# GpSimd's part of an attention and mixture-of-experts kernel: down-weight sums, row numbers and scatters placed anew

### What does this kernel compute?

```python
x = x + xattn(layernorm(x), ctx, mask)       # softmax(x ctx^T / sqrt(512)) ctx
x = x + ffn(layernorm(x), G, gate_w, up_w, down_w, lora_A, lora_B)
# ffn: scores = softmax(x G); value, indices = top_k(scores, 2); w = value at indices
# gated = silu(x gate_w[e]) * (x up_w[e])                  for the two experts e of a token
# out = sum_e w_e * (gated @ down_w[e] + (x lora_A[e]) @ lora_B[e])
```

### What does the change do?

The 16 sums stand at ticks 7, 9, 11, 15, ... 63 in place of 11, 15, ... 55, 58, 59, 62, 63. Where such a tick ends a group of four, GpSimd does its sum a tick later (the last one at tick 64). The loads follow, no longer always six steps ahead, on four semaphores in turn. GpSimd writes the row numbers in VectorE's place. After the sweep the last group's norms and differences stand between its left-over scatters, and from the third of these on two dependent 128x2 products (`rest`) stand behind each scatter, up to block 43.

```diff
--- before.py
+++ after.py
@@ -74,8 +74,11 @@
 
 WARM = 44, 12
 
-SUMS_AT = sorted([*range(TB * 2 + 3, B, TB), B - 6, B - 2])
+SUMS_AT = [TB + 3, TB * 2 + 1, *range(TB * 2 + 3, B, TB)]
 assert len(SUMS_AT) == 2 * E
+RESTED = 44
+ADDED_AT = [t + 1 if t % TB == TB - 1 else t for t in SUMS_AT]
+WEIGHTS_AT = [max(t - 6, TB + 1 + i) for i, t in enumerate(SUMS_AT)]
 TICKS = 2 * NQ + 3
 TALLY, EARLY_TABLE = TB * BA + 4, TB * BA + 10
 RANKED, SHARED, PACE, TABLE, SKIP = 1, 5, 3, 27, 34
@@ -128,7 +131,7 @@
         ident = const_sb[:, IDENT:IDENT + P]
         before, after, ones, tile_of = sb("before", [P], BF16), sb("after", [P], BF16), sb("ones", [P], BF16), sb("tile_of", [B], BF16)
         base = sb("base", [2 * E], BF16)
-        nhalf = sb("nhalf", [2, TB])
+        nhalf, pause = sb("nhalf", [2, TB]), sb("pause", [2, 2])
         pad, zeros = sb("pad", [ZW]), sb("zeros", [S])
         t1 = sb("t1", [2, KG])
         z_own = sb("z_own", [RO, ZW])
@@ -186,10 +189,10 @@
 
         x_loaded = [sem(f"x_loaded{i}") for i in range(RX)]
         cc_loaded = [sem(f"cc_loaded{i}") for i in range(RC)]
-        const_loaded, g_loaded, wg_loaded, dn_loaded, dn_hi_ready, dn_low_left, dn_ready = map(
-            sem, ("const_loaded", "g_loaded", "wg_loaded", "dn_loaded", "dn_hi_ready", "dn_low_left", "dn_ready"))
-        mask_loaded = sem("mask_loaded")
-        set_up, ones_set, pad_set, before_ready = sem("set_up"), sem("ones_set"), sem("pad_set"), sem("before_ready")
+        const_loaded, g_loaded, wg_loaded, dn_hi_ready, dn_low_left, dn_ready = map(
+            sem, ("const_loaded", "g_loaded", "wg_loaded", "dn_hi_ready", "dn_low_left", "dn_ready"))
+        mask_loaded, dn_loaded = sem("mask_loaded"), [sem(f"dn_loaded{i}") for i in range(4)]
+        rested, set_up, ones_set, pad_set, before_ready = sem("rested"), sem("set_up"), sem("ones_set"), sem("pad_set"), sem("before_ready")
         st1_done, mv1_ready, early_step, norm_step, xn_ready = map(sem, ("st1_done", "mv1_ready", "early_step", "norm_step", "xn_ready"))
         x_stats, x1_stats, moment, x_scale_ready, x_norm_ready = map(sem, ("x_stats", "x1_stats", "moment", "x_scale_ready", "x_norm_ready"))
         xT_done, xnT_ready, scores_done = map(sem, ("xT_done", "xnT_ready", "scores_done"))
@@ -297,9 +300,9 @@
                     if n == 10:
                         sp.wait_ge(pad_set, 2)
                     sp.dma_start(x1_rows[at:at + P, :], pad[:, D:ZW]).then_inc(padded[0], 16)
-                if n + 6 in SUMS_AT:
-                    i = SUMS_AT.index(n + 6)
-                    sp.dma_start(dn_part(i).bitcast(F32), dn[:, i % 2, i // 2, :]).then_inc(dn_loaded, 16)
+                if n in WEIGHTS_AT:
+                    i = WEIGHTS_AT.index(n)
+                    sp.dma_start(dn_part(i).bitcast(F32), dn[:, i % 2, i // 2, :]).then_inc(dn_loaded[i % 4], 16)
 
             def load_block(q):
                 k, at = divmod(q, NQ)
@@ -607,7 +610,7 @@
 
             def down_hi(i):
 
-                act.wait_ge(dn_loaded, 16 * (i + 1))
+                act.wait_ge(dn_loaded[i % 4], 16 * (i // 4 + 1))
                 if i >= 2:
                     act.wait_ge(dn_ready, i - 1)
                 act.activation(dn_hi[:, i % 2, :].bitcast(F32R), dn_part(i).bitcast(F32), ACT.Copy, scale=const_sb[:, SIGN:SIGN + 1]).then_inc(dn_hi_ready, 1)
@@ -870,10 +873,6 @@
                 dve.scalar_tensor_tensor(out=xe[:, own, W1:W2 + 1:2], in0=lexp[:, :, E:E + 2], scalar=0.5,
                                          in1=linv[:].rearrange("p (b o) -> p b o", o=1).broadcast_to([P, TB, 2]),
                                          op0=ALU.mult, op1=ALU.mult).then_inc(weight_ready, 1)
-
-            def number(m):
-
-                dve.tensor_scalar(xe[:, slots_of(m), TOKEN].bitcast(I32), const_sb[:, IDS:IDS + TB], float(TB * P * m), None, ALU.add).then_inc(token_ready, 1)
 
             def centre_g():
                 dve.wait_ge(mean_done, 1)
@@ -1046,7 +1045,6 @@
                     locate_place((t - 8) // TB)
                 if in_sweep(t, 9) and (t - 9) % TB == 0:
                     weigh_inverse((t - 9) // TB)
-                    number((t - 9) // TB)
                 if in_sweep(t, 3) and j is None:
                     stats_x1(t - 3)
                 if t == TALLY + 1:
@@ -1178,7 +1176,6 @@
                     locate_row(NB - 1)
                 if t == SHARED:
                     weigh_sum(NB - 1)
-                    number(NB - 1)
                     weigh_inverse(NB - 1)
                     weigh_row(NB - 1)
                 if t == SHARED + PACE:
@@ -1241,6 +1238,11 @@
                 pool.wait_ge(norm_step, 3 * m + 2)
                 pool.tensor_tensor(xe[:, own, SHIFT], neg[:, 1, :], xe[:, own, RSTD], ALU.mult).then_inc(norm_step, 1)
 
+            def number(m):
+
+                own = slice(TB * m % RE, TB * m % RE + TB)
+                pool.tensor_scalar(xe[:, own, TOKEN].bitcast(I32), const_sb[:, IDS:IDS + TB], float(TB * P * m), None, ALU.add).then_inc(token_ready, 1)
+
             def gaps(m):
                 mine = top[:, m % 2, :, :]
                 own = slice(TB * m % RE, TB * m % RE + TB)
@@ -1271,6 +1273,14 @@
                 pool.indirect_dma_start(out=x1_rows[:, :], out_offset=rows_at(row, ROW1), in_=row, in_offset=None,
                                         bounds_check=ROWS - 1, oob_is_err=False).then_inc(x1_scattered[m % (RE // TB)], 16)
 
+            def rest(i):
+
+                if i >= 1:
+                    pool.wait_ge(rested, 2 * i)
+                pool.tensor_tensor(pause[:, 1, :], pause[:, 0, :], pause[:, 0, :], ALU.mult).then_inc(rested, 1)
+                pool.wait_ge(rested, 2 * i + 1)
+                pool.tensor_tensor(pause[:, 0, :], pause[:, 1, :], pause[:, 1, :], ALU.mult).then_inc(rested, 1)
+
             def down_parts(i):
 
                 pool.wait_ge(dn_low_left, i + 1)
@@ -1288,9 +1298,10 @@
 
             pool.memset(ones[:], 1.0).then_inc(ones_set, 1)
             pool.memset(nhalf[:], -0.5).then_inc(set_up, 1)
+            pool.memset(pause[:], 1.0).then_inc(set_up, 1)
             pool.memset(avg, 1.0 / D).then_inc(avg_set, 1)
             pool.memset(pad[:], 0.0).then_inc(pad_set, 1)
-            pool.wait_ge(set_up, 1)
+            pool.wait_ge(set_up, 2)
             for i in range(len(early)):
                 early_norms(i)
             pool.wait_ge(pad_set, 1)
@@ -1298,6 +1309,8 @@
             pool.tensor_scalar(after[:], const_sb[:, BEFORE:BEFORE + P], -1.0, 1.0, ALU.mult, ALU.add).then_inc(after_set, 1)
             pool.tensor_scalar(pad[:, D + ROW2:D + TOKEN + 1].bitcast(I32), const_sb[:, PART:PART + 1].broadcast_to([P, 2]), float(ROWS), None, ALU.add).then_inc(pad_set, 1)
             for t in range(SWEEP):
+                if in_sweep(t, 9) and (t - 9) % TB == 0:
+                    number((t - 9) // TB)
                 if in_sweep(t, 10):
 
                     pool.wait_ge(x1_ready, min(t - 2, B))
@@ -1309,17 +1322,26 @@
                 if in_sweep(t, 7) and (t - 7) % TB == 0:
                     gaps((t - 7) // TB)
                     turn_gaps((t - 7) // TB)
-                if t in SUMS_AT:
-                    down_parts(SUMS_AT.index(t))
-            for n in range(SWEEP - 10, B - TB):
-                scatter_x1(n)
+                if t in ADDED_AT:
+                    down_parts(ADDED_AT.index(t))
+            last = range(SWEEP - 10, B - TB)
+            scatter_x1(last[0])
             norms(NB - 1)
+            scatter_x1(last[1])
             gaps(NB - 1)
             turn_gaps(NB - 1)
+            number(NB - 1)
+            rests = iter(range(RESTED + 2 * TB))
+            for n in last[2:]:
+                scatter_x1(n)
+                rest(next(rests))
             for q in range(2 * NQ):
                 scatter_block(q)
+                if q < RESTED:
+                    rest(next(rests))
                 if q % 3 == 2 and q // 3 in range(TB):
                     scatter_x1(B - TB + q // 3)
+                    rest(next(rests))
 
 
 def kernel(x, ctx_2048, mask_BxS2_bk0, L0_ffn_G, L0_ffn_gate_w, L0_ffn_up_w, L0_ffn_down_w, L0_ffn_lora_A, L0_ffn_lora_B):
```

### What did one profiled run look like?

The page is one execution under the profiler, slowest core; times in us unless marked ns, Lnnn a source line. Parts: engine busy times, 40 slices in busy tenths (PEclk is TensorE's granted clock), DMA queues, the critical chain, the costliest instruction groups (busy, mean ns, idle before and its releaser), DMA issues.

```text
span 530.9 us, 16151 instructions
## 1 busy us (share of the span) xinstructions
PE 500.1 (94%) x4040; PEld 439.5 (83%) x4040; DVE 470.0 (89%) x1883; ACT 343.9 (65%) x927; POOL 281.7 (53%) x381
## 2 busy tenths in 40 slices
PE   7999999999999997789899999999999999999894
PEld 6887888888887876678788899888999999999782
DVE  5999999999999996468898899898999999999785
ACT  4787887778887886465677778777444444444341
POOL 4236776677776676544443444444454454445434
PEclk9999999999999999798999999999999999999988
DMA  8999999999999999999988999968999999999822
GB/s 318 394 327 350 406 391 391 408 406 389 407 402 400 385 279 329 389 329 361 359 310 301 374 384 373 337 236 296 414 412 417 416 416 416 415 415 414 322 81 80
DMA packets 65607, 189.10 MB, mean 356 GB/s; under 512 B 9582, under 2 KB 9710, under 8 KB 65520
## 3 DMA queue, kind: packets, MB, share of 16 engines
q1 hardware_dynamic: 44352, 120.20, 60.9%
q0 software_dynamic: 20800, 67.65, 32.3%
q10 hardware_dynamic: 368, 0.22, 0.1%
HBM read 114.04 MB, written 78.73 MB: 363 GB/s over the span
## 4 chain that ended last, share of the span: by engine, by line
PE 79%; DVE 6%; issue 5%; ACT 1%; POOL 1%; POOLq 0%; DVEq 0%
PE rd L519 13%; PE bank L519 12%; PE bank L497 11%; PE bank L370 7%; PE rd L535 7%; PE rd L536 6%; PE rd L383 5%; PE rd L410 4%; PE bank L349 4%; PE rd L411 4%; PE rd L526 3%; PE rd L390 1%; DVE xe L797 1%; PE bank L403 1%; DVE z_own L1163 1%
## 5 line engine op out<-in xcount | busy, mean ns | idle before, releaser
L674 ACT COPY hT<-bank 128x512 f32<-128x512 f32 x140 | 82.0, 586 | 57.0 <-PE bank L497 54.6
L1271 POOL DMA_INDIRECT x_rows<-xe x64 | 64.5, 1009 | 44.4 <-DVE xe L797 26.8
L519 PE MATMUL rd<-wg_sb,hT 128*128 x560 | 82.6, 292 | 0.0
L519 PE MATMUL bank<-wg_sb,hT 128*128 x560 | 81.4, 289 | 0.4 <-issue 0.4
L370 PE MATMUL bank<-cc_sb,xnT 128*128 128x136 f32 x512 | 80.1, 286 | 0.0
L519 PEld LDWEIGHTS rd<-wg_sb,hT 128*128 128x128 f32 x560 | 75.1, 196 | 0.1
L519 PEld LDWEIGHTS bank<-wg_sb,hT 128*128 128x128 f32 x560 | 73.5, 192 | 0.7 <-issue 0.6
L535 PE MATMUL rd<-dn_a,ggT_a 128*128 x140 | 67.6, 483 | 4.0 <-issue 2.1
L370 PEld LDWEIGHTS bank<-cc_sb,xnT 128*128 128x128 f32 x512 | 68.4, 191 | 0.3
L1286 POOL DMA_INDIRECT out_x<-z_shared x41 | 40.0, 976 | 42.8 <-issue 34.0
L1163 DVE SCALAR_TENSOR_TENSOR z_shared<-rd,z_shared 128x512 f32<-128x512 f32 x77 | 57.7, 749 | 1.9 <-PE rd L536 0.2
(11 more groups left out here) (171 smaller groups left out, 1188.2 us busy)
## 6 DMA issues: line engine op xcount, KB each, us to landing
cc_sb<-in_cc SPq DMA_DIRECT2D x64, 532.0 KB
z_shared<-z_rows SPq DMA_DIRECT2D x41, 516.0 KB
x_sb<-in_x SPq DMA_DIRECT2D x64, 256.0 KB
z_own<-z_rows SPq DMA_DIRECT2D x29, 516.0 KB
z_shared<-x_rows SPq DMA_DIRECT2D x36, 260.0 KB
z_own<-x_rows SPq DMA_DIRECT2D x34, 260.0 KB
z_rows<-pad SPq DMA_DIRECT2D x8, 516.0 KB
wg_sb<-in_wg SPq DMA_DIRECT2D x8, 288.0 KB
```

What stands on the lines that cost most here:

```text
L519: mm = pe.matmul(gu_ps[q % 2][:, 0:GU], hT[:, q % 2, k, :], wg_flat[:, bass.ds(at + k * GU, GU)], start=(k == 0), stop=(k == KD - 1))
L674: act.copy(hT[:, q % 2, :, :], hT_ps[q % 2][:].rearrange("p (k s) -> p k s", k=KD)).then_inc(hT_ready, 1)
L1271: pool.indirect_dma_start(out=x1_rows[:, :], out_offset=rows_at(row, ROW1), in_=row, in_offset=None, bounds_check=ROWS - 1, oob_is_err=Fal ...
```

### How long did it take before?

| what | value |
|---|---|
| time, median of 3 runs | 533.33 us (532.49 to 533.64) |
| time of the profiled execution, and its span | 532.69 us, 530.9 us |
| TensorE busy | 500.1 us (94%) |
| VectorE busy | 470.0 us (89%) |
| ScalarE busy | 343.9 us (65%) |
| GpSimd busy | 281.7 us (53%) |
| DRAM traffic | 189.10 MB, mean 356 GB/s |
| chain that ended last | PE 79%, DVE 6%, issue 5%, ACT 1%, POOL 1% |

### What did the forecast say?

The prediction took TensorE and VectorE as almost full inside the sweep, GpSimd's own work as no bound, and the passage between the loops as where the change acts. 1 + 0.5 + 1 - 0.5 = 2 us gave 531.3 us, range 526.0 to 535.0.

### What happened to the run time?

The kernel now needs 1.5% less time.

The changed kernel took 525.34 us (523.86 to 528.89, 10 runs) beside 533.49 us (531.76 to 536.73, 10 runs) for the kernel before: ratio 0.9847, 95% interval 0.9816 to 0.9878, 8.2 us faster. On a second chip it was 525.14 beside 532.34 us, ratio 0.9868 (0.9837 to 0.9898). The kernel before is itself 528.5 us on a third chip, so runs from different chips are compared by their ratios to it. The profiled execution took 524.55 us, its span is 522.8 us.

A forecast was written before the change was run, and what follows sets the result against it.

The forecast's parts named there:

- the products were priced at nothing: Behind the scatters: small products, about 0.4 us, fit beside 0.92 us idle; 21 block buffers cover a lag; counted as nothing.
- The guess: Between the loops: a 4.06 us stretch waiting for nothing shown was taken for something delayed behind the scatters' full transfers.
- spreading the scatters: Between the loops: spreading left-over scatters takes 0 to 3 us off the 4.06 us and some clock loss; counted 1 us.
- the emptier last ticks: End of the sweep: ScalarE's 0.66 us wait and one or two 0.72 us passes go; some 1 us gained.
- Row numbers: 0.5 us was counted: VectorE loses 16 row numbers of 0.14 us, 2.2 us at most; 0.5 us counted because TensorE is as full beside it.
- the early loads and the late last sum: Two parts loaded earlier crowd the first loop's buffer filling; last 1.27 us sum comes a tick later; 0.5 us lost.
- the strongest counter-case: Second loop's start: last sum or early loads hold TensorE up, low clock lasts longer, 535.5 us; slower by over 0.2%: 0.26.

### Why the prediction missed the size

The forecast was 531.3 us, 2 us faster, with a range of 526 to 535; it came to 525.3, 8.2 us faster, below the range.

**The main cause: rows of scatters.** Where GpSimd issues three or more scatters about 1.3 us apart, TensorE, VectorE and ScalarE stand for microseconds, and TensorE's clock often falls to its lower level (1.2 GHz) behind it (granted clock 0.71 from 220 to 230 us in the kernel before). The kernel before has such rows at 198 us (three), 211 us (six) and 232 us (three, where late batches' scatters squeeze in between the first blocks'). The change breaks these three: the last seven batches with the passage between the loops went from 34.4 to 29.9 us, blocks 0 to 14 from 37.8 to 30.9 us. That rows cause the stall was shown by making one on purpose in a quiet stretch of the changed kernel: scatters were held back, which cost nothing while it lasted, and then issued eight in a row. TensorE was then busy for 5.89 of 10 us and ScalarE for 1.07, and twenty blocks took 49.4 us in place of 40.0.

**What rows do not cover.** A pair with room behind it does no harm in the first loop: the kernel before has one in nearly every four batches, and its batches 8 to 56 take 149.7 us, the changed kernel's, without them, 149.8. But in the second loop, in the kernel without the products, a pair followed by two more scatters after 1.6 to 1.7 and 1.9 us goes with a block that is 0.7 to 0.9 us longer; the three such places are about half of the 4.9 us that its blocks 0 to 14 lose. From which distance on scatters do no harm is not shown.

**The step that failed: the products were priced at nothing.** The prediction said that the two small products behind each scatter, 0.4 us in all, fit into GpSimd's idle time and that the 21 block buffers cover a lag, and took that for no effect. They did not fit: a scatter with products behind it is followed by the next after 2.0 us where it was 1.28, so a pair of products takes 0.7 us, and GpSimd fell up to 7.9 us behind. The buffers did cover that. But the products' worth lies in this very spacing, for which the sum had no term. With the products alone left out, blocks 0 to 14 took 35.8 us; in the five profiles that have them, 30.6 to 31.7: some 5 us. What they cost was missed too. When they end at block 43, GpSimd, still 5.0 us behind, catches up in a row of five: blocks 43 to 56 take 31.4 to 33.0 us in place of 27.1 to 28.0. With the products faded out, three of four kept up to block 69, that loss was gone, and the kernel took 0.9802 of the time before (0.9761 to 0.9844). By the measured ratios the products bring 3 to 4 us on balance: without them the kernel took 0.9926 of the time before, some 4 us less, and with them 0.9847 and 0.9868. The rest of the miss is that the change without the products gave 4 us where 2 were counted.

**Right in place, short in size: the passage.** The guess was that something is delayed there behind the scatters' transfers, and 1 us was counted for spreading the scatters, with 1 us more for the emptier last ticks. From batch 56 to block 0 the two gave 4.5 us. The sums and row numbers alone gave 2.8 us of it (31.6 us), the order and the products alone 3.6 (30.8 us): they overlap, though profiles of one and the same program differ by 1.5 us here. The sums' part is in part the same cause, since the row of three at 198 us directly follows the crowded sums of ticks 58 and 59; with the old sums put back, batches 58 to 60 took 9.0 us, with the new ones 6.7. How much of that is the row and how much ScalarE's passes was not taken apart. That the transfers are what holds the others up is not borne out: in the row made on purpose they were as full as before it (DMA share 1.02 and 1.03).

**Row numbers: 0.5 us was counted, none is seen.** Batches 8 to 56 take the same time to 0.1 us before and after.

**The cost was too low.** Counted were 0.5 us for the early loads and the late last sum. Batch 56 ends 0.9 to 2.1 us later in all kernels with the early loads, and batch 8 is late already (42.0 to 43.2 us, with the old loads 41.2 and 41.5). The last sum ends at 211.7 us, before at 210.8, and the strongest counter-case, a later start of the second loop, did not happen: block 0 is done at 222.8 us, before at 225.2.

**What stays open.** Apart, the sums with the row numbers gave a ratio of 0.9922, order with products 0.9910, and all together 0.9847 and 0.9868, so the halves nearly add up. What the products bring on balance is less sure: in the single profiles their gain and their loss are both about 5 us, while the ratios with and without them, not all from the same chip, differ by 3 to 4 us. And 2 us of the gain lie behind block 110, where no operation is changed: all kernels have a row of four scatters near 495 us. Behind it the clock fell in the profile before (0.76 from 503 to 508 us) and in that of the sums and row numbers alone, the two that need 23.1 us from block 130 on; in the six others it stayed at 1.00 there and they need 21.3 to 21.9. So these 1.6 us may be luck.

### What carries over to other kernels?

Look at how an engine's operations follow one another, not only at its busy share: GpSimd was half idle, and yet the three compute engines beside it stood where its scatters ran in a row. Where such a row comes from catching up, spread the work that made the engine late, or space the scatters; and whoever spaces them must let the lag that this makes go gradually, or the same row comes back at the end of the spacing. An engine's slack is no proof that an addition to it is free, or that it is worthless.

### What was not expected of the hardware?

Scatters in a row stop engines that wait for nothing of theirs. In the run with the row made on purpose, the transfers were no scarcer than before it (DMA share 1.02 and 410 GB/s from 430 to 440 us, 1.03 and 412 in the 10 us before), so a shortage of bandwidth is not it. What is late is the hand-over from engine to engine. Here is a product of TensorE in that row, and ScalarE's operation that reads it:

```profile
430.28 1.15 PE L522 MATMUL bank<-wg_sb,hT 128*128 x8
...
434.91 0.22 ACT L683 ACTIVATE th<-bank 128x64 f32<-128x64 f32 x1 [3.85 <-PE rd L522]
```

TensorE ends at 431.43 us, and ScalarE, idle since 431.06, begins 3.5 us later; one block earlier, at 429.44 us, it began within 0.1 us. By which path the row delays this is not shown by any run here.

One known path is too small. In the stretch of blocks 0 to 43, VectorE's first copy in the kernel before and in the changed one (groups by line: count, busy us, mean ns, idle before):

```profile
L1152 DVE CAST ggT_a<-ggT_a 32x128 fp32r<-32x128 f32 x43 | 11.2, 259 | 1.3
```

```profile
L1150 DVE CAST ggT_a<-ggT_a 32x128 fp32r<-32x128 f32 x43 | 9.9, 230 | 1.3
```

The copy is 1.3 us shorter in all, of 9.0 us that the stretch gained; it takes up to 486 ns before and 295 ns after. The Trainium skill (SBUF — State Buffer, section "SBUF: two separate sides") says that GpSimd and VectorE, in those of its operations that use a second port, take turns at one pair of ports, and that the later one is held for the other's whole instruction. The trace agrees with it in part: the six longest copies before (340 to 486 ns) began during a scatter and end 0.05 us behind it, but most copies that ran beside a scatter took their usual 220 ns. TensorE's and ScalarE's standing still is not explained by it.
